# Graph, recurrent and attention layers on one core: set-up order, one tile to VectorE, shorter scalar chains, unread products in TensorE's pauses

## The diff under test

- ScalarE's queue issues the adjacency, then W1 (with a semaphore of its own), and only then loads its function table and issues the vectors, the rows and the other matrices, which before came in this order behind the table load and the adjacency.
- In layer 0 ScalarE normalises three tiles of four; the fourth is done by VectorE as multiply-add and, in a later instruction, a maximum with zero.
- In layers 0 and 1 VectorE computes variance plus epsilon and the negated mean, and GpSimd is left with two operations per group of four. The inverse root of the degrees is put ahead of the second group's parameters.
- The two halves of the hidden layer hand over one by one (`l0_w`, `l0_y`, `l0b_r`). The batch norm's scalar steps treat both halves in one instruction.
- In the second pass VectorE takes the statistics of a group ahead of the next group's bias.
- TensorE makes products whose results nobody reads (`spin`): 3 at the start, 6 and 5 in the pauses for the two batch norms, 4 ahead of layer 1's first aggregation.

```diff
 MASKED = -1e30
+SPIN_FIRST, SPIN_BN1, SPIN_BN2, SPIN_L1 = 3, 6, 5, 4
+ACT_TILES = 3
...
-        def normalise(act, ph, g, par, used):
+        def normalise(act, ph, g, par, used, count=GT):
...
+
+        def affine_tile(eng, g, par, i):
+
+            return eng.tensor_scalar(tile(st_0[:, 1, par, :], i), X[:, bass.ds((g * GT + i) * P, P)],
+                                     norm[:, 0, par, 0, i:i + 1], norm[:, 0, par, 1, i:i + 1], ALU.mult, ALU.add)
+
+        def relu_tile(eng, par, i):
+            h = tile(st_0[:, 1, par, :], i)
+            return eng.tensor_scalar(h, h, 0.0, None, ALU.max)
...
+            if ph in ("l0", "l1"):
+                last.then_inc(s(ph + "_mom"), 1)
+                dve.wait_ge(s(ph + "_mom"), g + 1)
+                nc.vector.tensor_scalar(var_eps[:, 0, par, :], moments[:, 0, par, :, 1], EPS, None, ALU.add)
+                last = nc.vector.tensor_scalar(shift[:, 0, par, :], moments[:, 0, par, :, 0], -1.0, None, ALU.mult)
...
+        def short_params(ph):
+
+
+            def stage(g, par):
+                scale, bias = (norm[:, 0, par, k, :] for k in range(2))
+                nc.gpsimd.wait_ge(s(ph + "_var"), g + 1)
+                past(nc.gpsimd, s(ph + "_h"), g - 1)
+                if ph == "l0":
+                    past(nc.gpsimd, s("l0_dve_z"), g - 1)
+                nc.gpsimd.tensor_tensor(scale, var_eps[:, 0, par, :], half_neg[:], ALU.pow).then_inc(s(ph + "_rstd"), 1)
+                nc.gpsimd.wait_ge(s(ph + "_rstd"), g + 1)
+                nc.gpsimd.tensor_tensor(bias, scale, shift[:, 0, par, :], ALU.mult).then_inc(s(ph + "_norm"), 1)
+            return stage
...
             def first_params(g, par):
-                norm_params("l0")(g, par)
-                if isinstance(g, int) and g == 1:
+                if g == 1:
                     pool.wait_ge(s("deg_ready"), 1)
                     nc.gpsimd.tensor_tensor(deg[:, 5:6], deg[:, 4:5], half_neg[:, 0:1], ALU.pow).then_inc(s("dinv_ready"), 1)
+                short_params("l0")(g, par)
 
...
-            for m in range(HALVES):
-                last = nc.gpsimd.tensor_tensor(bn[:, m, 3:4], bn[:, m, 2:3], half_neg[:, 0:1], ALU.pow)
-            last.then_inc(s("bn1_rstd"), 1)
+            pool.wait_ge(s("bn1_var"), 1)
+            nc.gpsimd.tensor_tensor(bn[:, 0:HALVES, 3], bn[:, 0:HALVES, 2], half_neg[:, 0:HALVES],
+                                    ALU.pow).then_inc(s("bn1_rstd"), 1)
             pool.wait_ge(s("bn2_var"), 1)
             nc.gpsimd.tensor_tensor(bn[:, 2, 3:4], bn[:, 2, 2:3], half_neg[:, 0:1], ALU.pow).then_inc(s("bn2_rstd"), 1)
 
...
-            each_group([(0, norm_params("l1"))])
+            each_group([(0, short_params("l1"))])
...
-            act.preload_act_table_set("sigmoid_and_others")
             act.dma_start(mats[:, M_EYE, :], mats_d[:, M_EYE, :]).then_inc(eye_in, 16)
             act.wait_ge(zeroed, 2)
             for b in range(2):
                 q = slice(b * T, (b + 1) * T)
                 act.dma_start(A[q, q], adj_d).then_inc(adj_in, 16)
                 act.dma_start(AT[q, q], adjt_d).then_inc(adj_in, 16)
+            act.dma_start(mats[:, M_W1A:M_W2A, :], mats_d[:, M_W1A:M_W2A, :]).then_inc(w1_in, 16)
+            act.preload_act_table_set("sigmoid_and_others")
             act.dma_start(vecs[:], vecs_d).then_inc(vecs_in, 16)
-            act.dma_start(rows[:], rows_d.unsqueeze(0).broadcast_to([P, N_ROWS, P])).then_inc(vecs_in, 16)
-            act.dma_start(mats[:, 0:M_EYE, :], mats_d[:, 0:M_EYE, :]).then_inc(mats_in, 16)
-
-            def evacuate(g, par, bank, dst, ready, used, done, need=None):
+            act.dma_start(rows[:], rows_d.unsqueeze(0).broadcast_to([P, N_ROWS, P])).then_inc(rows_in, 16)
+            act.dma_start(mats[:, M_W2A:M_EYE, :], mats_d[:, M_W2A:M_EYE, :]).then_inc(mats_in, 16)
...
             def l0_hidden(g, par):
-                act.wait_ge(s("l0_w"), g + 1)
+                if g == 0:
+                    act.wait_ge(vecs_in, 16)
                 for m in range(HALVES):
-                    last = nc.scalar.activation(Y1[:, m, bass.ds(g * GC, GC)], PS[:, 2 + 2 * m + par, :], ACT.Identity,
-                                                bias=vecs[:, V_B1 + m:V_B1 + m + 1])
-                last.then_inc(s("l0_y"), 1)
+                    act.wait_ge(s("l0_w"), HALVES * g + m + 1)
+                    nc.scalar.activation(Y1[:, m, bass.ds(g * GC, GC)], PS[:, 2 + 2 * m + par, :], ACT.Identity,
+                                         bias=vecs[:, V_B1 + m:V_B1 + m + 1]).then_inc(s("l0_y"), 1)
 
             each_group([
-                (0, lambda g, par: normalise(act, "l0", g, par, s("l0_agg"))),
-                (1, lambda g, par: evacuate(g, par, par, st[:, 2, par, :], s("l0_agg"), s("l0_w"), s("l0_e"))),
+                (0, lambda g, par: normalise(act, "l0", g, par, s("l0_agg"), ACT_TILES)),
+                (1, lambda g, par: evacuate(g, par, par, st[:, 2, par, :], s("l0_agg"), s("l0_w"), s("l0_e"), HALVES)),
                 (2, l0_hidden)])
 
...
             def l0_act(g, par):
                 past(act, s("l0b_w"), g - 1)
                 for m in range(HALVES):
-                    last = nc.scalar.activation(st[:, 4 + m, par, :], Y1[:, m, bass.ds(g * GC, GC)], ACT.Relu,
-                                                bias=bn[:, m, 5:6], scale=bn[:, m, 4:5])
-                last.then_inc(s("l0b_r"), 1)
+                    nc.scalar.activation(st[:, 4 + m, par, :], Y1[:, m, bass.ds(g * GC, GC)], ACT.Relu,
+                                         bias=bn[:, m, 5:6], scale=bn[:, m, 4:5]).then_inc(s("l0b_r"), 1)
...
-            def hidden_stats(g, par):
-                dve.wait_ge(s("l0_y"), g + 1)
-                for m in range(HALVES):
-                    last = nc.vector.bn_stats(ystats[:, m, bass.ds(g, 1), :], Y1[:, m, bass.ds(g * GC, GC)])
-                last.then_inc(s("l0_hst"), 1)
-
-            each_group([(0, first_stats), (5, two(hidden_stats))], turns=XQ)
-
-            def batch_norm(k, gamma, beta, name):
-
-                nc.vector.tensor_scalar(bn[:, k, 2:3], bn[:, k, 1:2], EPS, None, ALU.add).then_inc(s(name + "_var"), 1)
-
-            def batch_norm_end(k, gamma, beta, done):
-                nc.vector.tensor_tensor(bn[:, k, 4:5], bn[:, k, 3:4], vecs[:, gamma:gamma + 1],
-                                        ALU.mult).then_inc(s("bn_chain"), 1)
-                dve.wait_ge(s("bn_chain"), 2 * k + 1)
-                nc.vector.tensor_tensor(bn[:, k, 6:7], bn[:, k, 0:1], bn[:, k, 4:5], ALU.mult).then_inc(s("bn_chain"), 1)
-                dve.wait_ge(s("bn_chain"), 2 * k + 2)
-                return nc.vector.tensor_tensor(bn[:, k, 5:6], vecs[:, beta:beta + 1], bn[:, k, 6:7], ALU.subtract)
-
-            dve.wait_ge(s("l0_hst"), NG)
+            def hidden_stats(g, m):
+                dve.wait_ge(s("l0_y"), HALVES * g + m + 1)
+                nc.vector.bn_stats(ystats[:, m, bass.ds(g, 1), :], Y1[:, m, bass.ds(g * GC, GC)]).then_inc(s("l0_hst"), 1)
+
+            def tile_affine(g, par):
+                dve.wait_ge(s("l0_norm"), g + 1)
+                past(dve, s("l0_agg"), g - 1)
+                affine_tile(nc.vector, g, par, ACT_TILES).then_inc(s("l0_dve_z"), 1)
+
+            def tile_relu(g, par):
+                dve.wait_ge(s("l0_dve_z"), g + 1)
+                relu_tile(nc.vector, par, ACT_TILES).then_inc(s("l0_dve_h"), 1)
+
+            each_group([(0, first_stats), (5, lambda g, q: hidden_stats(g, 0)), (1, two(tile_affine)),
+                        (5, lambda g, q: hidden_stats(g, 1)), (1, two(tile_relu))], turns=XQ)
+
+            def variances(first, last, name):
+
+                nc.vector.tensor_scalar(bn[:, first:last, 2], bn[:, first:last, 1], EPS, None, ALU.add).then_inc(s(name + "_var"), 1)
+
+            def scale_and_shift(first, last, gamma, beta, name):
+                n = last - first
+                nc.vector.tensor_tensor(bn[:, first:last, 4], bn[:, first:last, 3], vecs[:, gamma:gamma + n],
+                                        ALU.mult).then_inc(s(name + "_chain"), 1)
...
+            scale_and_shift(0, HALVES, V_G1, V_BE1, "bn1")
+
+
+            dve.wait_ge(vecs_in, 16)
+            dve.wait_ge(rows_in, 16)
             nc.vector.tensor_scalar(mask[:], A[:], 0.0, MASKED, ALU.is_equal, ALU.mult)
             nc.vector.memset(ones_bf[:], 1.0)
...
-            each_group([(0, out_bias), (1, out_stats)])
+            each_group([(1, out_stats), (0, out_bias)])
...
+            def spin(bank, times, data):
+
+                for _ in range(times):
+                    mm(PS[:, bank, :], data[:, 0:P], data, start=True, stop=True)
+
+            pe.wait_ge(x_in[0], 16)
+            spin(7, SPIN_FIRST, X[:, 0:GC])
             pe.wait_ge(s("dinv_diag"), 1)
             mm(PS[:, 0, 0:P], An[:], Dinv[:], start=True, stop=True).then_inc(s("ahat_mm"), 1)
...
                 pe.wait_ge(s("l0_h"), g + 1)
...
+                    pe.wait_ge(w1_in, 16)
```

(98 more changed lines are left out.)

## The program it belongs to

```python
h = relu(layernorm(x)); x = x + L0(h)   # the layer that the change touches
h = relu(layernorm(x)); x = x + L1(h)   # two graph products, then LSTMs over windows of 1 to 4 tokens
h = relu(layernorm(x)); x = x + L2(h)   # graph convolutions
h = relu(layernorm(x)); x = x + L3(h)   # attention over the graph

def L0(features, A, W1, b1, g1, be1, W2, b2, g2, be2):
    A_norm = A + eye(n)
    deg = sum(A_norm, 0) + sum(A_norm, 1) - diagonal(A_norm)
    dinv = rsqrt(deg)
    A_hat = A_norm * dinv[:, None] * dinv[None, :]
    x = einsum('nm,bmd->bnd', A_hat, features).reshape(-1, d)
    h = relu(batchnorm(x @ W1.T + b1, g1, be1))      # statistics over all rows; 256 hidden channels
    return batchnorm(h @ W2.T + b2, g2, be2)
```

## The kernel as it stood

| | |
|---|---|
| time, median of 3 runs | 601.99 us (601.15 to 602.81) |
| profiled execution, its own time | 601.46 us |
| its span in the profile | 598.9 us |
| TensorE busy | 546.8 us (91%) |
| VectorE busy | 461.9 us (77%) |
| ScalarE busy | 444.8 us (74%) |
| GpSimd busy | 167.6 us (28%) |
| mean granted TensorE clock | 0.977 |
| first matrix product starts | 10.16 us |
| first product of the second pass (L844) starts | 70.12 us |
| first transpose of the third pass (L809) starts | 105.41 us |

### Its profile

The page is one execution under the profiler, slowest core; times in us unless marked ns, Lnnn a source line. Parts: engine busy times, 40 slices in busy tenths (PEclk is TensorE's granted clock), DMA queues, the critical chain, the costliest instruction groups (busy, mean ns, idle before and its releaser), DMA issues.

```text
span 598.9 us, 9677 instructions
## 1 busy us (share of the span) xinstructions
PE 546.8 (91%) x2984; PEld 436.6 (73%) x2984; DVE 461.9 (77%) x1249; ACT 444.8 (74%) x922; POOL 167.6 (28%) x307
## 2 busy tenths in 40 slices
PE   2999597699999999999999999999989999999974
PEld 2545232488887788888988888867777888888863
DVE  4775677589966999988977778887568989898774
ACT  3999485599968888878767666575758787878763
POOL 4553000343390000000000001131356566564320
PEclk9999799599999999999999999999999999999997
DMA  7300000030000000000000000000000000000001
GB/s 236 122 2 1 0 1 1 0 109 34 2 1 0 1 2 1 1 0 2 1 1 1 1 1 0 2 1 2 0 1 7 31 36 20 36 20 36 20 35 53
DMA packets 5697, 12.22 MB, mean 20 GB/s; under 512 B 1040, under 2 KB 1296, under 8 KB 5520
## 3 DMA queue, kind: packets, MB, share of 16 engines
q1 hardware_dynamic: 4752, 10.49, 4.9%
q10 hardware_dynamic: 896, 1.14, 0.7%
HBM read 7.43 MB, written 4.19 MB: 19 GB/s over the span
## 4 chain that ended last, share of the span: by engine, by line
PE 52%; DVE 6%; ACT 5%; issue 2%; POOL 1%; DVEq 0%; ACTq 0%; POOLq 0%
PE PS L987 19%; PE PS L996 10%; PE PS L802 9%; PE PS L809 4%; PE PS L938 2%; PE PS L962 2%; PE PS L921 2%; PE PS L905 2%; PE PS L948 1%; ACT gates L524 1%; ACT early L321 1%; DVE cell L765 1%; DVE ig L763 1%; DVE gates L781 1%; POOL norm L348 1%
## 5 line engine op out<-in xcount | busy, mean ns | idle before, releaser
L524 ACT ACTIVATE gates<-PS,gate_bias 128x512 f32<-128x512 f32 (+1 forms) x230 | 145.0, 672 | 32.2 <-PE PS L996 22.7
L987 PE MATMUL PS<-h_hi,w 128*128 128x512 f32 (+1 forms) x460 | 145.8, 385 | 3.3 <-DVE h_lo L684 1.4
L987 PEld LDWEIGHTS PS<-h_hi,w 128*128 128x128 f32 x460 | 86.4, 188 | 21.2 <-issue 3.1
L987 PE MATMUL PS<-h_lo,w 128*128 128x512 f32 (+1 forms) x230 | 88.1, 383 | 0.0
L996 PE MATMUL PS<-s_hi,w 128*128 128x512 f32 (+1 forms) x256 | 82.1, 382 | 1.1 <-DVE s_lo L785 1.0
L392 POOL TENSOR_TENSOR early<-h_hi,h_lo 128x512 f32<-128x512 f32 x16 | 21.4, 1341 | 193.2 <-DVE h_lo L785 193.2
L348 POOL TENSOR_TENSOR norm<-var_eps,half_neg 128x4 f32<-128x4 f32 x64 | 66.8, 1044 | 21.0 <-ACT st L321 13.6
L329 DVE BATCH_NORM_STATS2 tstats<-X 128x6 f32<-128x128 f32 x256 | 55.5, 279 | 7.2 <-DMA X<-in_x 5.1
L321 ACT ACTIVATE st<-X,norm 128x128 f32<-128x128 f32 x128 | 53.4, 509 | 9.2 <-POOL norm L352 9.2
L781 DVE TENSOR_TENSOR gates<-gates 128x512 f32<-128x512 f32 (+1 forms) x66 | 44.3, 671 | 16.0 <-ACT gates L538 15.6
L996 PEld LDWEIGHTS PS<-s_hi,w 128*128 128x128 f32 x256 | 48.0, 188 | 9.6 <-DVE s_lo L785 2.0
(11 more groups left out here) (121 smaller groups left out, 1094.2 us busy)
## 6 DMA issues: line engine op xcount, KB each, us to landing
X<-in_x SPq DMA_DIRECT2D x16, 256.0 KB, 3.9
out<-X SPq DMA_DIRECT2D x16, 256.0 KB, 2.0
raw_w<-in_lstm SPq DMA_DIRECT2D x1, 2048.0 KB, 7.9
mats<-in_mats ACTq DMA_DIRECT2D x1, 768.0 KB, 8.9
rows<-in_rows ACTq DMA_DIRECT2D x1, 192.0 KB, 6.7
mats<-in_mats ACTq DMA_DIRECT2D x1, 64.0 KB, 3.4
A<-in_adj ACTq DMA_DIRECT2D x2, 16.0 KB, 3.7
AT<-in_adjt ACTq DMA_DIRECT2D x2, 16.0 KB, 3.7
```

What stands on the lines that cost most here:

```text
L524: nc.scalar.activation(gates[:, n % 2, gate, 0:width(p)], bank(gate, n, p), func, bias=gate_bias[:, col:col + 1]).then_inc(s(name + "_done ...
L987: last = mm(bank(gate, n, p), wt[:, p - 1, gate, :], windows((h_hi, h_lo)[part], p, j, half, u), start=k == 0, stop=k == 2 and j == 0)
```

## A guess before measuring

The prediction took ScalarE to set the first stage's pace, and TensorE, with VectorE close, the next stage's. Its terms, 2 + 1.3 + 3.8 + 3.0 - 1.5 = 8.6 us, gave 593.4 us, range 589.5 to 597.5.

## Timing with the edit

Faster: a run takes 2.3% less time than it did.

The changed kernel takes 588.1 us (median of 4 runs, 587.64 to 589.16) where the kernel before took 602.0 us (601.15 to 602.81): a ratio of 0.9772, 95% interval 0.9757 to 0.9787. The profiled execution took 589.16 us, with a span of 587.1 us; the spans of the four executions were 587.1, 586.3, 585.6 and 585.6 us and their mean granted clocks 0.990, 0.990, 0.994 and 0.994, so the trace shows the slowest of the four.

What follows compares the result with a forecast made beforehand.

Steps and rivals of the forecast that it cites:

- the gain per group: Layer 0's first pass: one of four tiles moved off ScalarE saves 0.12 us per group, 2 us in all.
- the start: Up to the first aggregations: inverse root ahead of the second group's parameters, W1 early and clock already up gain 1.3 us.
- the charge of 1.5 us in layer 1: Layer 1: two more VectorE operations per group use up the slack of TensorE and VectorE, costing 1.5 us.
- the clock behind the pauses: Second pass: 64 products fall from 30.29 to 27.5 us, 2.8 us back; transposes and layer 1's first aggregation gain 2.5 us.
- the unread products hold real work up: First pause: shortened by about 2.5 us, of which six unread products, 5.2 us long, take back 1.5 us: 1 us net.

## Review

### Why the prediction was too cautious

**The main cause.** Two parts of the change, of about the same size, account for over half of the 13.9 us. The first is ScalarE's shorter work in layer 0's first pass, where VectorE normalises one of four tiles. ScalarE had no idle time there before and has none after; its period fell from 3.16 to 2.78 us per group. With the tile given back to ScalarE alone the kernel took 592.21 us instead of 588.1 us, and the period was 3.15 us again: 4.1 us, the largest gain at any one place. The second is the products that nobody reads, which keep TensorE's clock up: without them the kernel took 593.19 us, so they bring 5.1 us together, laid in four places; 2.3 us of that are the start's, since the kernel without the first three alone took 590.4 us. Without either part it took 596.16 us, so the two together are 8.1 us. The other 5.9 us need neither: in the traces of that kernel 1.1 us of them lie at the start, 0.6 us at the end of the first pass, 2.2 us between the passes (6.32 us before, 4.12 us after) and 0.5 us in the second pause; the last 1.5 us are not placed. Which of the smaller edits brings which of these was not tried part by part.

**Where it failed: the gain per group.** The prediction put ScalarE's period at 3.0 us, counted as seven instructions of 23 in a window of 10 us, set TensorE's and VectorE's new needs at 2.8 us, and then counted 0.12 us per group, 2 us in all. The traces show 0.38 us per group, 5.0 us over the pass: 4.6 us in twelve steady periods, and 0.4 us in the last group, from whose normalisation to the first product behind the pass it takes 6.89 us with three tiles on ScalarE and 7.28 us with four. This is the largest part of the miss. Three things were wrong. A count in a window can be off by one instruction in 23, that is 0.13 us of period, as large as the gain looked for; from the start of one group's normalisation to the next it was 3.16 us. TensorE was taken for the next limit, at 2.8 us, but it needs 2.61 us where it catches up, and ScalarE, freed by the 0.4 us that the prediction itself named, still sets the pace at 2.78 us. And even its own 3.0 and 2.8 us leave 0.2 us per group, 3.2 us over 16 groups; the cut to 0.12 us had no reason given. VectorE came close, 9.90 of 10 us busy, but with two operations per group taken from it again the period stayed at 2.77 us.

**Where it failed: the start.** 1.3 us were forecast from the earlier transfers, the order of the scalar steps and a clock already up. By ScalarE's timeline the fourth group's normalisation starts at 17.67 instead of 18.07 us, 0.4 us earlier. Two things took the rest: the clock fell again in this execution (0.68 and 0.50 between 12 and 16 us), and TensorE waited 1.05 and 0.72 us for the tile made by VectorE ahead of the first two aggregations. In the kernel with GpSimd's four operations back, whose traced execution kept the clock, the fourth group starts at 16.59 us, 1.5 us earlier than before the change, so the estimate holds where the clock does. With 0.6 us at the end of the pass, where nothing had been counted, the traces show 6.0 us up to there against 3.3 us forecast.

**Where it failed: the charge of 1.5 us in layer 1.** VectorE was 9.27 of 10 us busy there and got two more operations per group; the prediction charged 1.5 us. TensorE's period stayed at 3.98 and 3.97 us, with VectorE at 9.78 of 10 us: the slack was used, and no time was lost. With those two operations given back to GpSimd in layers 0 and 1 the kernel took 588.48 us, no less than 588.1 us.

**What held: the clock behind the pauses.** It was forecast that the 64 products of the second pass would fall from 30.29 to 27.5 us; they take 27.63 us, and 30.29 us again without the unread products. Behind the second pause layer 1's first aggregation was to be quicker; it takes 1.16 us instead of 2.07 us, and its stage is 2.3 us shorter (2.5 us forecast). The second pause lost the 0.5 us forecast, 5.00 to 4.54 us. The window's 0.70 behind the first pause is a mean: in windows of 1 us the granted clock of the kernel before reads 0.50 (1.2 GHz) from 70 to 73 us, then 0.99 and 1.00 (2.4 GHz). The 8 products of layer 1's first aggregation take 2.07 us where it reads 0.50, and 1.16 us in the changed kernel, where it reads 1.00. The Trainium skill, "TensorE: Matmul & The Clock Gate", section "What's actually happening", says that the array's default is half rate, that activity lifts it, and that there are only these two levels; the traces here agree.

**What held: the unread products hold real work up.** It was forecast that six of them between the passes end 1.5 us after the second pass's input is ready. With three instead of six the second pass started 1.5 us earlier relative to the first pass's end, with its clock kept (27.73 us for the pass). The work ahead of the second pass shortened the wait by 2.2 us (6.32 to 4.13 us) where 2.5 us were forecast, so 0.7 us were left net of the unread products, and not 1 us.

**The sum.** By the trace's stretches the forecast's 8.6 us became 11.8 us: 2.7 us more up to the end of the first pass, 0.5 us less to the end of the second (3.3 us, not 3.8 us), 1.2 us more from there to the LSTMs (2.7 us, not 1.5 us), and -0.2 us behind. The rest up to 13.9 us is not in the two spans: the changed kernel's profiled execution lies 1.1 us above its median and that of the kernel before 0.5 us below its own, and the device time is 2.1 us longer than the span in the one and 2.6 us in the other.

### What to carry to other kernels

Read the period of a stage from the start of one repeated instruction to its next in the timeline, not from a count in a window, and take a relieved engine's gain whole down to the next engine's need, read where that engine catches up and waits for nobody (2.61 us here, not 2.8 us). Work that fitted into VectorE's free time cost nothing in the steady part of either stage here; its price was at the start, where the added instructions stand in a chain (0.6 us). Fill a pause only up to the time at which its input comes: an idle rest of 0.86 us did not bring the clock down, and six unread products where three sufficed delayed the next pass by 1.5 us in the trace, though the time of the whole kernel fell by only 0.65 us with three, which is within the noise.

### What the runs showed of the hardware

The granted clock's column didn't show a slow start. In the kernel without the first unread products the first window reads 1.00, although its products take 0.24 us each, twice the time of later ones:

```profile
10.00:20.00 10.00, 8.95 (x34) 6.42 (x33) 9.33 (x55) 6.49 (x14) 4.10 (x9) 1.00 0.84 298
```

The Trainium skill, "TensorE: Matmul & The Clock Gate", section "Seeing it yourself", warns that the recorded throttle events can't be fully trusted; this trace agrees, as the products' own durations show.

The first unread products don't always hold. In the profiled execution of the changed kernel the clock fell again behind them (short windows, then TensorE's timeline), although TensorE was idle for no more than 1.05 us at a time in between:

```profile
12.00:14.00 2.00, 1.46 (x7) 1.50 (x8) 1.91 (x13) 1.14 (x3) 1.39 (x3) 0.68 0.96 366
14.00:16.00 2.00, 2.00 (x6) 0.97 (x5) 1.87 (x12) 1.05 (x3) 1.20 (x3) 0.50 0.68 226
```

```profile
12.54 1.89 PE L841 MATMUL PS<-AhatT,st 128*128 128x128 f32 x8 [0.72 <-DVE st L334]
```

In the kernel with GpSimd's four operations, which has the same unread products, it didn't:

```profile
12.35 1.16 PE L838 MATMUL PS<-AhatT,st 128*128 128x128 f32 x8 [0.45 <-ACT st L323]
```

The first pass ended at 57.83 us in the one and at 56.75 us in the other. The changed kernel's own executions have spans of 587.1 and 586.3 us at a mean clock of 0.990, and twice 585.6 us at 0.994, about the same step; that it is this fall of the clock which parts them is likely, but only one of them was traced. The traced kernel with three products in the first pause shows the fall too (its second eight products take 1.71 us), and the one with four tiles on ScalarE doesn't (1.16 us).
